# Attention with rotary halves: projections of q, k and V moved to other steps of a head group, and k's low part ahead of q's rotation on GpSimd

### What does this kernel compute?

```python
q = x @ Wq + bq                      # x: 8 batches, 512 rows, 128 wide, layer-normed
k, v = jnp.split(x @ Wkv + bkv, [H * DQK], axis=-1)
q = _rope(q.reshape(b, s, H, DQK).transpose(0, 2, 1, 3))   # t1*cos - t2*sin, t1*sin + t2*cos
k = _rope(k.reshape(b, s, H, DQK).transpose(0, 2, 1, 3))
scores = jnp.einsum('bhqd,bhkd->bhqk', q, k) * (1.0 / np.sqrt(DQK))
probs = jax.nn.softmax(jnp.where(causal, scores, -jnp.inf), axis=-1)
x = x + jnp.einsum('bhqk,bhkd->bhqd', probs, v).reshape(b, s, H * DV) @ Wo + bo
# then x = x + shared expert + the one chosen of 8 experts, of layernorm(x)
```

### What does the change do?

QA, KA and KB go from steps 8, 9 and 10 to 4, 5 and 6, V01 and V23 from 4 and 5 to 9 and 10, LNT (x turned) from 6 to 3, WO from 7 to 8, LG from 3 to 11. ACT casts k's high part in step 1 and not 2, q's in step 3 and not 4. The tiles xt_hi and xt_lo get two buffers, one for even and one for odd batches. On POOL a group's order becomes k_low, rotate of q, q_low, q_first of the next group, the second norm, k_products and rotate of the next group, and the first norm last, one group sooner.

```diff
--- before.py
+++ after.py
@@ -46,7 +46,7 @@
 
 KA, KB, QA, QB, OT0, OT1, V01, V23, WO, BACK, LNT, LN2, LG = range(13)
 
-SLOT_OF = {QB: 0, OT0: 1, OT1: 2, LG: 3, BACK: 3, V01: 4, V23: 5, LNT: 6, WO: 7, QA: 8, KA: 9, KB: 10, LN2: 11}
+SLOT_OF = {QB: 0, OT0: 1, OT1: 2, LNT: 3, BACK: 3, QA: 4, KA: 5, KB: 6, WO: 8, V01: 9, V23: 10, LN2: 11, LG: 11}
 FIRST_CHUNKS = 10
 
 
@@ -129,8 +129,8 @@
     xn2_t = sb("xn2_t", [P, QT, EMB], F32)
     xt2 = sb("xt2", [P, SEQ], F32)
     wg_s = sb("wg_s", [P, EXPERTS], F32)
-    xt_hi = sb("xt_hi", [P, SEQ], F16)
-    xt_lo = sb("xt_lo", [P, SEQ], F16)
+    xt_hi = sb("xt_hi", [P, 2, SEQ], F16)
+    xt_lo = sb("xt_lo", [P, 2, SEQ], F16)
 
     k_half = sb("k_half", [P, 2, SEQ], F32)
     qa_half = sb("qa_half", [P, SEQ], F32)
@@ -397,22 +397,23 @@
 
             def group_work(G, norm=None, norm2=None, next_k=True):
 
+                k_low(G)
                 rotate(G, 1)
-                k_low(G)
-                if norm is not None:
-                    norm_rows(norm)
                 q_low(G)
+                if next_k:
+                    q_first(G + 1)
                 if norm2 is not None:
                     norm2_rows(norm2)
                 if next_k:
-                    q_first(G + 1)
                     k_products(G + 1)
                     rotate(G + 1, 0)
+                if norm is not None:
+                    norm_rows(norm)
 
             def batch(b, last):
                 for hg in range(NG):
                     if not (last and hg == NG - 1):
-                        group_work(NG * b + hg + 1, b + 1 if hg == 1 and not last else None,
+                        group_work(NG * b + hg + 1, b + 1 if hg == 0 and not last else None,
                                    b if hg == 1 else None, not (last and hg == NG - 2))
 
             rstd_of(0)
@@ -439,7 +440,7 @@
             def xt_high(b, at):
                 m, bank = at
                 act.wait_ge(chunk, m + 1)
-                nc.scalar.copy(xt_hi[:, :], ps_m[:, bank, :]).then_inc(xt_h, 1)
+                nc.scalar.copy(xt_hi[:, b % 2, :], ps_m[:, bank, :]).then_inc(xt_h, 1)
 
             def xt2_copy(b, at):
                 m, bank = at
@@ -514,10 +515,10 @@
                         if not tail:
                             for c in range(2):
                                 if t == SLOT_OF[(V01, V23)[c]]:
-                                    v_first(G, c, (hg + 1) % 2, chunk_at(b, hg, (V01, V23)[c]), False)
-                            if t == 2:
+                                    v_first(G, c, (hg + 1) % 2, chunk_at(b, hg, (V01, V23)[c], last), False)
+                            if t == 1:
                                 high(G, 0, False)
-                            if t == 4:
+                            if t == 3:
                                 high(G, 1, False)
                         if t == SLOT_OF[QA] and not (last and hg >= NG - 2):
                             q_bias(G + 1, (hg + 2) % NG, chunk_at(b, hg, QA))
@@ -601,7 +602,7 @@
 
             def xt_low(b, bank):
                 dve.wait_ge(xt_h, b + 1)
-                nc.vector.tensor_tensor(xt_lo[:, :], ps_m[:, bank, :], xt_hi[:, :], ALU.subtract).then_inc(xt_l, 1)
+                nc.vector.tensor_tensor(xt_lo[:, b % 2, :], ps_m[:, bank, :], xt_hi[:, b % 2, :], ALU.subtract).then_inc(xt_l, 1)
 
             def q_products(G, ab, hg, at, first):
 
@@ -719,7 +720,7 @@
                         if not tail:
                             for c in range(2):
                                 if t == SLOT_OF[(V01, V23)[c]]:
-                                    v_low(g + 1, c, (hg + 1) % 2, chunk_at(b, hg, (V01, V23)[c])[1])
+                                    v_low(g + 1, c, (hg + 1) % 2, chunk_at(b, hg, (V01, V23)[c], last)[1])
                         for c in range(2):
                             if t == SLOT_OF[OT0 + c]:
                                 ot_low(g, c, chunk_at(b, hg, OT0 + c, last))
@@ -846,21 +847,23 @@
                 elif before == LG:
                     pe.wait_ge(lgd, b + 1)
 
-            def project_qk(kind, hg, bank):
-                split3(ps_m[:, bank, :], wqk_hi[:, hg, kind, :], wqk_lo[:, hg, kind, :], xt_hi[:, :], xt_lo[:, :]).then_inc(chunk, 1)
-
-            def project_v(c, hg, bank):
+            def project_qk(kind, hg, bank, x):
+                split3(ps_m[:, bank, :], wqk_hi[:, hg, kind, :], wqk_lo[:, hg, kind, :], xt_hi[:, x, :], xt_lo[:, x, :]).then_inc(chunk, 1)
+
+            def project_v(c, hg, bank, x):
                 for u in range(2):
                     t = 2 * c + u
-                    last = split3(ps_m[:, bank, u * GW:(u + 1) * GW], xt_hi[:, t * P:(t + 1) * P], xt_lo[:, t * P:(t + 1) * P],
+                    last = split3(ps_m[:, bank, u * GW:(u + 1) * GW], xt_hi[:, x, t * P:(t + 1) * P], xt_lo[:, x, t * P:(t + 1) * P],
                                   wv_hi[:, hg, :], wv_lo[:, hg, :])
                 last.then_inc(chunk, 1)
 
-            def project(kind, hg, bank):
+            def project(kind, G, bank):
+
+                hg, x = G % NG, G // NG % 2
                 if kind <= QB:
-                    project_qk(kind, hg, bank)
+                    project_qk(kind, hg, bank, x)
                 else:
-                    project_v(0 if kind == V01 else 1, hg, bank)
+                    project_v(0 if kind == V01 else 1, hg, bank, x)
 
             def turn_x(b, xn, ln, bank):
                 pe.wait_ge(ln, 13 * b + 13)
@@ -938,9 +941,9 @@
                 if kind in (KA, KB, QA):
                     if hg == 2:
                         pe.wait_ge(xt_l, b + 2)
-                    project(kind, (hg + 2) % NG, bank)
+                    project(kind, g + 2, bank)
                 elif kind in (QB, V01, V23):
-                    project(kind, (hg + 1) % NG, bank)
+                    project(kind, g + 1, bank)
                 elif kind in (OT0, OT1):
                     turn_o(kind - OT0, 2 * g + kind - OT0 + 1, bank)
                 elif kind == BACK:
```

### What does the profiler show before the change?

One profiled execution on the slowest core, in us unless ns is written; L12 is line 12 of the kernel. 1 busy time (PEld: TensorE's weight loads), 2 busy tenths in 40 slices (PEclk: granted clock), 3 DMA queues, 4 the chain that ended last, 5 costly groups with the idle time before them and its releaser, 6 DMA issues. The chain is left out here.

```text
span 1134.0 us, 25932 instructions
## 1 busy us (share of the span) xinstructions
PE 949.8 (84%) x9149; PEld 734.8 (65%) x9149; DVE 826.1 (73%) x1735; ACT 762.5 (67%) x1932; POOL 722.9 (64%) x451
## 2 busy tenths in 40 slices
PE   3578998888898989889898989898986588879995
PEld 1456766666676766667666767666664466558884
DVE  5767888778787867776786878787876677636663
ACT  4467887778688868777786888787874356524442
POOL 3458667667776676585677767756740286746664
PEclk9689999999899989998998999999998599879998
DMA  6785555666565555556665655566660344212220
GB/s 231 154 161 131 114 112 121 149 140 142 126 142 118 113 131 116 126 125 139 130 145 116 149 115 114 131 129 139 142 152 19 139 148 123 79 44 61 70 62 13
DMA packets 71694, 136.38 MB, mean 120 GB/s; under 512 B 13168, under 2 KB 32502, under 8 KB 71312
## 3 DMA queue, kind: packets, MB, share of 16 engines
q1 hardware_dynamic: 68048, 128.39, 50.3%
q0 software_dynamic: 3520, 6.32, 1.9%
HBM read 20.85 MB, written 11.70 MB: 29 GB/s over the span
## 5 line engine op out<-in xcount | busy, mean ns | idle before, releaser
L653 DVE TENSOR_REDUCE negmax<-ps_s 128x1 f32<-128x128 f32 (+3 forms) x512 | 236.9, 483 | 146.6 <-PE ps_s L909 144.8
L906 PE MATMUL ps_s<-stack 128*128 128x128 f32 (+3 forms) x1024 | 265.8, 362 | 67.8 <-DMA stack<-halves 56.8
L484 ACT ACTIVATE probs<-ps_s,negmax 128x128 f32<-128x128 f32 (+3 forms) x512 | 270.0, 533 | 63.8 <-DVE negmax L653 62.5
L659 DVE TENSOR_TENSOR pt_lo<-ps_pt,pt_hi 128x384 f16<-128x384 f32 (+1 forms) x384 | 228.6, 595 | 42.0 <-ACT pt_hi L492 42.0
L918 PE MATMUL ps_pt<-ident,probs 128*128 128x128 f32 x1280 | 222.5, 289 | 25.2 <-ACT probs L484 24.0
L492 ACT CAST pt_hi<-ps_pt 128x384 f16<-128x384 f32 (+1 forms) x384 | 198.9, 518 | 2.3 <-PE ps_pt L918 1.9
L906 PEld LDWEIGHTS ps_s<-stack 128*128 128x128 f32 x1024 | 149.9, 198 | 76.7 <-DMA stack<-halves 65.5
L370 POOL TENSOR_TENSOR prod<-k_half,rope 128x1024 f32<-128x1024 f32 x64 | 151.6, 2387 | 70.7 <-ACT k_half L463 70.6
L932 PEld LDWEIGHTS ps_o<-v_parts,pt_hi 128*128 128x128 f16 x2560 | 147.8, 99 | 75.0 <-DVE pt_lo L659 26.4
L932 PE MATMUL ps_o<-v_parts,pt_hi 128*128 128x64 f16 x2560 | 166.5, 194 | 13.4 <-DVE pt_lo L659 13.1
L385 POOL TENSOR_TENSOR rot<-prod 128x1024 f32<-128x1024 f32 x62 | 147.0, 2387 | 20.9 <-DVE prod L612 16.1
(11 more groups left out here) (185 smaller groups left out, 1992.6 us busy)
## 6 DMA issues: line engine op xcount, KB each, us to landing
stack<-halves SPq DMA_DIRECT2D x512, 192.0 KB, 3.9
w_raw<-w_experts_dram SPq DMA_DIRECT2D x8, 768.0 KB, 4.9
routed<-zero_row SPq DMA_DIRECT2D x1, 2515.5 KB, 20.0
rows<-routed SPq DMA_DIRECT2D x39, 64.5 KB
xn<-xn_t SPq DMA_DIRECT2D x9, 256.0 KB, 4.3
xt_all<-xt SPq DMA_DIRECT2D x9, 256.0 KB, 4.0
rope<-rope_dram SPq DMA_DIRECT2D x1, 2048.0 KB, 9.6
xt_raw<-xt_all SPq DMA_DIRECT2D x8, 256.0 KB, 4.5
```

The lines of the kernel that those rows point to most:

```text
L484: last = nc.scalar.activation(probs[u][:, cols], ps_s[:, j % 2, cols], ACT.Exp, bias=negmax[:, par, i, h:h + 1], accum_out=rowsum[:, par, ...
L653: last = nc.vector.tensor_reduce(negmax[:, par, i, h:h + 1], ps_s[:, j % 2, cols], AX_X, ALU.max, negate=True)
L659: nc.vector.tensor_tensor(pt_lo[u][:, :, :].rearrange("p k q -> p (k q)"), ps_pt[:, j % 2, 0:len(UNITS[u]) * P], pt_hi[u][:, :, :].rearran ...
L906: nc.tensor.matmul(ps_s[:, j % 2, cols], st[:, part, q0:q0 + P], st[:, 0, 0:w], start=(cols.start == 0 and part == 1), stop=False, skip_gr ...
```

### How long did it take before?

| | before |
|---|---|
| median of 3 runs | 1132.99 us (1131.2 to 1142.32) |
| profiled execution, its own time | 1135.83 us |
| its span | 1134.0 us |
| busy PE, PEld | 949.8 (84%), 734.8 (65%) |
| busy DVE, ACT, POOL | 826.1 (73%), 762.5 (67%), 722.9 (64%) |
| granted TensorE clock, mean | 0.94 |
| 160 to 260 us: PE, DVE, ACT, POOL | 88.61, 77.80, 78.90, 71.14 of 100 us |

### What was predicted before the run?

The prediction took the attention's loop making the next stack as the bound: 17.2 + 9.5 = 26.7 us a group against 25.6, 34 us more at worst, taken as 26 us: 1159 us, range 1105 to 1182.

### Faster or slower?

Run time went up by 3.9%.

| | before | after |
|---|---|---|
| median | 1133.2 us (4 runs, 1131.2 to 1142.32) | 1179.32 us (4 runs, 1174.28 to 1182.95) |
| ratio after / before, 95% interval | | 1.0388, 1.032 to 1.0456: slower |
| profiled execution, its span | 1134.0 us | 1178.0 us |
| score matmuls, first to last start | 42.2 to 860.7 us | 42.8 to 900.9 us |
| granted TensorE clock, mean | 0.94 | 0.923 |

A forecast was written before the change was run, and what follows sets the result against it.

The forecast's parts named there:

- 17.2 + 9.5 = 26.7 us: Attention group: 17.2 us from q's low part to a landing-released k cast, 9.5 us in series behind it; 25.6 us before.
- The loop through the landings: Attention: k cast waits for sixteen transfers, then k low part, q's rotation, cast and low part follow; 26.7 us a group.
- k's cast would wait in most groups: ACT's cast of k, in step 1 after the change, will wait for the last group's landed transfers in most groups.
- The base of the sum, 25.6 us a group before: Score matmuls before the change: 42.2 to 860.7 us, 32 groups, 25.6 us each, set against 26.7 us.
- the norm off the path gives nothing beyond this loop: Norm no longer stands between the two low parts on POOL; claimed to give nothing beyond the loop making the next stack.
- The standstill of ACT in step 3: ACT stands still in steps 1 and 3 while it waits, and PE soon after; no size given.
- I take 26 us more, as some landings will come sooner: Whole kernel: 26 us more than before, below the worst case of 34 us, giving 1159 us.
- a bound of 34 us: Attention at worst: 1.1 us a group more, times 31, is 34 us more.
- The strongest way to the other side: Landings early enough (15 us): stack waits shrink by half, norm's 3.5 us in 8 batches added; about 1100 us; faster 0.24.
- the 57 us of waits for stack: PE's idle ending with a transfer of stack, the rotated halves, before the change; would shrink by half if landings come early.

### Why was the prediction right, and where its sizes were off?

The cause is POOL's order. By forming k's low part first, the change puts q's rotation (2.36 us) behind k's cast on ACT, into two loops from one group to the next. With that order alone put back the changed kernel took 1093.46 us and not 1179.32; with that order alone put into the kernel before, 1190.86 us and not 1134.6. The rest of the change is worth 41 us. How that divides was not tested, but rows go with two parts of it. PE's waits for the transferred halves fell from 56.8 us to 3.3 us when the projections and the norm had moved and POOL's order was put back. And the norm, which the kernel before runs between the two low parts in one group of four, is off the path. Two groups of the kernel before, the first of them with the norm at its start (length; busy time and instructions of PE, PEld, DVE, ACT, POOL; granted clock; DMA share; GB/s):

```profile
186.47:214.36 27.89, 23.38 (x252) 17.82 (x250) 19.97 (x48) 20.20 (x54) 22.82 (x16) 0.94 0.60 133
214.36:238.98 24.62, 23.44 (x265) 18.19 (x264) 20.26 (x41) 20.19 (x56) 16.73 (x8) 1.00 0.60 129
```

The seven groups with the norm take 27.8 to 29.3 us, the others, but for the first, 24.3 to 25.9 us. With the changed kernel's norm and projections and the old order on POOL the groups behind the first take 23.8 to 25.5 us; the seven places make up 28 of the 43 us by which 30 groups together are shorter.

In the changed kernel the two loops come out at nearly one length, so that removing one yields little:

- Through the transfers: end of q's low part, about 17.0 us, at the least 16.9, until all sixteen copies have landed, cast of k, k's low part, rotation, cast of q, q's low part, 9.3 us: 26.3 us. Where they land later, up to 18.5 us, it is as much longer. This one the prediction named, with 17.2 + 9.5 = 26.7 us.
- Through ACT in its order: cast of k, k's low part and rotation on POOL, cast of q 5.8 us later, then ACT's ten steps to the next cast of k, in which it also waits for PE and DVE, 20.5 us: 26.35 us. Of this 1.6 us is the clock of TensorE.

With q's cast one step later the second loop opened and 12 us came back (1167.74 us); with two buffers of halves the first opened and 25 us came back (1154.38 us); with both, 85 us (1094.54 us).

The clock's part shows in the kernel with two buffers and q's cast left where it was, in which only the second loop is closed. Groups with the same instructions and the same standstill of ACT, some 2.1 us, last 24.6 us where the granted clock is 1.00 and 26.1 to 26.3 us where it is 0.93 or 0.94. The clock fell in 16 of its 23 groups without x's turn and in 3 of the 7 with it, 19 x 1.6 = 30 us by estimate, half of the 60 us that moving q's cast then took off. In the changed kernel all eight groups that neither waited for a landing nor held x's turn had a granted clock of 0.93 or 0.94. So the second loop, 24.6 us at full clock, is as long as the first only with the clock's fall.

Point by point:

- "The loop through the landings grows to 26.7 us, 34 us at worst": right in mechanism and in length. That k's cast would wait in most groups was wrong for the changed kernel, where it did in 15 of 31 (22.8 us); with q's cast a step later it did in 30.
- The base of the sum, 25.6 us a group before, is a mean of two kinds: 24.3 to 25.9 us, and 27.8 to 29.3 us with the norm. The change lengthened the first kind, some 24.8 us on average, by 1.9 us and took the norm's excess off the second, so that "the norm off the path gives nothing beyond this loop" is right only for the new length, not for the difference. The 23 groups of the changed kernel without x's turn last 26.7 us on average, the very length predicted. That is in part luck: the loop counted is 26.3 us where the copies land soonest, and some groups were held by the other one.
- The standstill of ACT in step 3 was told as a side effect without a term. It was a loop of its own, 69.6 us of waits of ACT, 2.25 us a group, and the main reason that PE waits 77.3 us for probabilities (36.9 us with POOL's order put back). No landing that comes sooner shortens it.
- That gave the step that failed in size: "I take 26 us more, as some landings will come sooner". The measured difference is 46 us. The prediction discounted a bound of 34 us where it should have added the next terms. The traces divide the difference: 30 groups, from the second cast of k to the last, took 813.3 us and not 775.1, 38 us more. Of these 26 us come from groups of 26.7 us in place of 25.8 us (their mean before) and 12 us from seven groups that are longer yet, by the term below. Some 8 us lie outside these groups, 4 us of them outside the attention's scores, and stay unexplained. That the first part is just the 26 us forecast is luck: the prediction came to it from 34 us and a discount without a row behind it.
- One such term was missed. x is turned in step 3 and read by a projection in step 4; between them stand ACT's cast, itself behind the standstill, and DVE's low part. PE waited 28.9 us for it, 25 us of them in seven groups, which last 28.4 us on average and not 26.7: 7 x 1.7 = 12 us. With the turn one step earlier the kernel took 1163.62 us, 16 us less.
- The strongest way to the other side, about 1100 us if the landings come early: the 57 us of waits for stack did vanish, and with one line put back the kernel is at 1093.46 us. Its condition was mis-stated: landings need not come earlier (they still took 16.9 us); the part behind them had to be shorter, 7.0 and not 9.3 us.

The Trainium skill, GPSIMD Engine Reference, section "Elementwise — side-by-side cycle accounting", gives 4497 ns for an addition of two tensors of 2048 float32 a partition; half of that, an estimate by that page, is 2.25 us for 1024. The trace has 2.36 us and agrees within 5%. The Trainium skill, Perfetto Trace Analysis, section "Optimization Strategy", says that the same gap repeating on the engine that should be saturated can mean too few buffers. Here the gap repeated on ACT, 64% busy in the changed kernel and not the fullest engine (67.5 us before k's cast in 30 groups, with q's cast in step 4), and a second buffer took it away with 73 us; where the standstill was left in, the same buffer was worth 25 us.

### What carries over to other kernels?

Where several engines pass one tile around per iteration, write down each loop from one iteration to the next, the one through the transfers that free a buffer and the one through an engine's own program order, and add up what the change puts in series in each; the longest sets the time and the second longest what a cure of the first gives. Take the base from groups of one kind and not from a mean over groups with and without an extra piece, and look at the granted clock of the groups before calling two loops equal. An engine at 61% busy can set the time by the order of two operations alone, so put first the one whose input is ready, and not the one whose input is still awaited. If a moved piece lands one step ahead of its reader, count the hops between the two.

### What did the runs show of the hardware that was not expected?

PE can pay for a standstill twice. In the changed kernel PE had nothing from about 438.1 to 441.96 us; then the granted clock fell, and matmuls of 512 columns took 0.58 to 0.63 us that take 0.38 us otherwise. Busy time by stretch of the changed kernel (length; busy time and instructions of PE, PEld, DVE, ACT, POOL; granted clock; DMA share; GB/s):

```profile
432.00:438.00 6.00, 3.41 (x44) 2.84 (x42) 3.98 (x9) 3.52 (x8) 3.13 (x2) 1.00 0.34 99
438.00:442.00 4.00, 0.19 (x3) 0.08 (x3) 0.88 (x2) 2.44 (x7) 2.85 (x2) 0.86 0.00 0
442.00:448.00 6.00, 6.00 (x38) 3.82 (x39) 2.13 (x4) 3.16 (x7) 3.74 (x3) 0.52 0.62 129
448.00:454.00 6.00, 6.00 (x69) 4.42 (x68) 4.09 (x8) 4.55 (x15) 5.89 (x3) 1.00 1.03 226
```

In the 6 us from 442 on the granted clock is 0.52, nearly all of it at 1.2 GHz, the lower of the two levels, and 38 matmuls go where 69 go in the 6 us behind. After the shorter standstill of ACT in step 3 it is milder: 0.72 from 469 to 475 us, after PE had been busy for 1.97 of the 3 us before. The same standstill does not always bring the clock down. In the kernel with two buffers of halves and q's cast left in step 3, PE waited 2.31 us for probabilities until 477.73 us and again until 580.91 us. Stretches of about 3 us around the two waits and of 6 us behind them:

```profile
475.80:478.80 3.00, 1.07 (x7) 0.75 (x8) 1.07 (x3) 2.98 (x8) 1.86 (x1) 1.00 0.00 0
478.80:485.00 6.20, 6.20 (x71) 4.37 (x69) 4.24 (x9) 5.42 (x16) 6.20 (x4) 1.00 0.75 160
...
578.90:581.90 3.00, 0.99 (x7) 0.72 (x8) 1.07 (x4) 2.90 (x8) 1.85 (x2) 0.99 0.00 0
581.90:588.10 6.20, 6.20 (x57) 4.43 (x55) 3.05 (x7) 4.61 (x15) 6.20 (x4) 0.73 0.74 155
```

After the first the clock stayed at 1.00, after the second it was 0.73 for 6.2 us; the group with the fall lasts 1.6 us longer. Why it fell in one and not in the other these rows do not show. How much of the 46 us is clock was not measured by itself, since the kernel before has such falls too, 0.88 to 0.94 in its seven groups with the norm.
